# Splitting the expert weights during the mixing units instead of at the head of the expert phase

**Profiler page.** One profiled execution on the slowest core, in us unless ns is written; L12 is line 12 of the kernel. 1 busy time (PEld: TensorE's weight loads), 2 busy tenths in 40 slices (PEclk: granted clock), 3 DMA queues, 4 the chain that ended last, 5 costly groups with the idle time before them and its releaser, 6 DMA issues. The chain is left out here.

```text
span 1305.6 us, 24949 instructions
## 1 busy us (share of the span) xinstructions
PE 984.0 (75%) x8476; PEld 708.6 (54%) x8477; DVE 803.3 (62%) x2064; ACT 561.4 (43%) x1032; POOL 520.9 (40%) x377
## 2 busy tenths in 40 slices
PE   6879997777899988988340599999703369999970
PEld 6855554445578766787340366666503336666640
DVE  6845688885586878444579544444368854444436
ACT  4459885754644565543377133333201123332320
POOL 5830438156644344311268244444206023443420
PEclk9989998988889989999655699999955579999995
DMA  6313421303010000100275011111151011111116
GB/s 226 107 29 95 116 66 23 106 22 86 11 32 6 8 11 22 22 2 1 85 212 162 29 56 56 55 55 56 43 141 50 24 33 53 56 56 56 56 54 200
DMA packets 72115, 84.12 MB, mean 64 GB/s; under 512 B 47840, under 2 KB 52640, under 8 KB 71520
## 3 DMA queue, kind: packets, MB, share of 16 engines
q1 hardware_dynamic: 58016, 43.68, 12.1%
q0 software_dynamic: 8256, 22.56, 5.7%
q10 hardware_dynamic: 5760, 16.78, 4.4%
HBM read 56.45 MB, written 26.53 MB: 64 GB/s over the span
## 5 line engine op out<-in xcount | busy, mean ns | idle before, releaser
L1213 POOL DMA_INDIRECT y_d<-e_ys,e_target x86 | 84.9, 987 | 235.3 <-DVE e_ys L1538 235.3
L1398 ACT ACTIVATE e_gt_h<-ps 128x512 f16<-128x512 f32 x86 | 51.3, 597 | 227.9 <-PE ps L1301 227.9
L1291 PE MATMUL ps<-experts_hi,e_xt_h 128*128 x344 | 132.4, 385 | 0.7 <-ACT e_xt_h L1389 0.5
L1291 PE MATMUL ps<-experts_hi,e_xt_l 128*128 x344 | 132.3, 385 | 0.0
L1291 PE MATMUL ps<-experts_lo,e_xt_h 128*128 x344 | 132.2, 384 | 0.0
L1526 DVE SCALAR_TENSOR_TENSOR e_raw<-ps,e_raw 128x512 f32<-128x512 f32 x86 | 59.5, 692 | 110.1 <-PE ps L1291 110.1
L1204 POOL DMA_INDIRECT e_raw<-zn_d,e_token x86 | 84.2, 979 | 83.5 <-DVE e_target L1505 58.0
L1530 DVE TENSOR_TENSOR e_gt_l<-ps,e_gt_h 128x512 f16<-128x512 f32 x86 | 59.5, 692 | 66.6 <-ACT e_gt_h L1398 66.6
L1311 PE MATMUL ps<-experts_hi,e_gt_h 128*128 x344 | 93.8, 273 | 3.1 <-DVE e_gt_l L1530 3.1
L1311 PE MATMUL ps<-experts_hi,e_gt_l 128*128 x344 | 93.8, 273 | 0.0
L1311 PE MATMUL ps<-experts_lo,e_gt_h 128*128 x344 | 93.8, 273 | 0.0
(11 more groups left out here) (247 smaller groups left out, 3091.4 us busy)
## 6 DMA issues: line engine op xcount, KB each, us to landing
e_raw<-experts_dram ACTq DMA_DIRECT2D x24, 512.0 KB, 3.9
e_wide<-y_d SPq DMA_DIRECT2D x16, 576.0 KB, 4.7
t_xin<-x_dram SPq DMA_DIRECT2D x8, 864.0 KB, 4.6
gram_d<-g_gsb SPq DMA_DIRECT2D x128, 40.5 KB
g_gram<-gram_d SPq DMA_DIRECT2D x4, 1296.0 KB, 5.9
zn_d<-e_wide SPq DMA_DIRECT2D x16, 288.0 KB, 2.7
g_w_out<-rest_dram ACTq DMA_DIRECT2D x16, 256.0 KB, 2.7
w_d<-g_w_out SPq DMA_DIRECT2D x4, 648.0 KB, 3.0
```

What stands on the lines that cost most here:

```text
L1213: nc.gpsimd.indirect_dma_start(m.y_d, bass.IndirectOffsetOnAxis(ap=target[:, q:q + 1], axis=0), ys[q % 2][:], None).then_inc(scattered[q % ...
L1291: last = nc.tensor.matmul(m.ps[:, 2 * p + c, :], x, w[:, bass.ds(e * (KD * FE) + k * FE, FE)], start=(n == 0), stop=(n == 3 * KD - 1))
L1398: nc.scalar.activation(gt_h[:], m.ps[:, GT, :], ACT.Copy).then_inc(gt_hi, 1)
```

**Timings so far.**

| what | value |
|---|---|
| median of 3 runs | 1305.64 us (1301.66 to 1307.83) |
| time of the profiled execution | 1307.31 us (span 1305.6 us) |
| TensorE busy | 984.0 us (75%) |
| VectorE busy | 803.3 us (62%) |
| ScalarE busy | 561.4 us (43%) |
| GpSimd busy | 520.9 us (40%) |

**Computes.**

```python
h = patches(images) @ W_proj.T + b_proj + pos_emb
h = h + attn(layernorm(h))        # attn: x + (delta rule) @ Wo, then x + gelu(layernorm(x) @ W1 + b1) @ W2 + b2
z = layernorm(h); z0 = z
for _ in range(2):
    zn = rmsnorm(z) * norm_w
    scores = softmax(zn @ router_w)
    vals, idx = top_k(scores, 2); vals = vals / (sum(vals) + EPS)
    z = z + sum over the two experts e of vals[e] * ((silu(zn @ w1[e]) * (zn @ w3[e])) @ w2[e])
out = h + z
```

**Modification.** Split and store move into mixing units 4 to 7: the sync engine loads raw pieces into three staging slots (in buffers that the solved systems leave free), ScalarE writes the upper half, VectorE the lower one, and both go to DRAM as fp16. At the head of the expert phase ScalarE issues eight loads of 1.5 MB that bring all halves back. Besides, the last solved batch is cut differently into the units, the banks of the inner products are turned by two, the down products of the last units are cut in parts around other work, and GpSimd's first values come before one of its roots. The diff, cut to its core:

```diff
+        whole = lambda t: t[:].rearrange("p a b -> p (a b)")
+        e_raw = [whole(gram)[:, 0:PIECE], whole(gram)[:, PIECE:2 * PIECE], whole(square[2])[:, 0:PIECE]]
+        e_high, e_low = ([w[:, c * PIECE:(c + 1) * PIECE] for w in (whole(square[0]).bitcast(F16), whole(square[1]).bitcast(F16), whole(w_out))]
+                         for c in range(2))
+        E_UNITS = {4: (0, 3, 7), 5: (7, 10, 14), 6: (14, 17, 21), 7: (21, 24, 24)}
+        EARLY = 6
...
+        EARLY = 6
         BANKS = 4
+        inner_bank = lambda f: (f + 2) % BANKS
...
-            def feed_down(u):
+            def feed_down(u, j0, j1):
                 pe.wait_ge(y_taken, ONE + u)
                 pe.wait_ge(a_hi, ONE + u * FC + FC)
                 pe.wait_ge(a_lo, ONE + u * FC + FC)
...
-                for j in range(TPU):
+                for j in range(j0, j1):
                     terms = [x for f in range(FC) for x in passes(
                         at_h[:, f, j * TT:(j + 1) * TT], at_l[:, f, j * TT:(j + 1) * TT],
                         m.w2_hi[:, f * D:(f + 1) * D], m.w2_lo[:, f * D:(f + 1) * D])]
                     for i, (a, b) in enumerate(terms):
                         last = nc.tensor.matmul(fed_ps[:, j * D:(j + 1) * D], a, b, start=(i == 0), stop=(i == len(terms) - 1))
+                if j1 == TPU:
+                    last.then_inc(y_ready, 1)
+
+            def feed_down_last(u):
+                pe.wait_ge(y_taken, ONE + u)
+                for f0, f1 in ((0, EARLY), (EARLY, FC)):
+                    pe.wait_ge(a_hi, ONE + u * FC + f1)
+                    pe.wait_ge(a_lo, ONE + u * FC + f1)
+                    for j in range(TPU):
+                        for f in range(f0, f1):
+                            for i, (a, b) in enumerate(passes(at_h[:, f, j * TT:(j + 1) * TT], at_l[:, f, j * TT:(j + 1) * TT],
+                                                              m.w2_hi[:, f * D:(f + 1) * D], m.w2_lo[:, f * D:(f + 1) * D])):
+                                last = nc.tensor.matmul(fed_ps[:, j * D:(j + 1) * D], a, b, start=(j != 1 and f == 0 and i == 0),
+                                                        stop=(j != 0 and f == FC - 1 and i == 2))
                 last.then_inc(y_ready, 1)
 
             logits(0)
@@ -585,7 +611,7 @@
             for u in range(UNITS):
                 out_project(u)
                 if u >= 1:
...
-                    feed_down(u - 1)
+                    feed_down(u - 1, 0, TPU if u + 2 < UNITS else TPU - 1)
...
+                else:
+                    feed_down(u - 1, TPU - 1, TPU)
                 feed_up(u)
-            feed_down(UNITS - 1)
+            feed_down_last(UNITS - 1)
...
+            def expert_hi(t):
+                act.wait_ge(e_loaded[t % 3], 16 * (t // 3 + 1))
+                if t >= 3:
+                    act.wait_ge(e_stored[t % 3], 32 * (t // 3))
+                nc.scalar.activation(e_high[t % 3], e_raw[t % 3], ACT.Copy, scale=WS).then_inc(e_hi, 1)
+
             for u in range(UNITS):
+                if u in E_UNITS:
+                    for t in range(E_UNITS[u][0], E_UNITS[u][2]):
+                        expert_hi(t)
                 if u + 1 < UNITS:
                     heads(u + 1)
...
+            def expert_lo(t):
+                dve.wait_ge(e_hi, ONE + t + 1)
+                nc.vector.scalar_tensor_tensor(e_low[t % 3], e_raw[t % 3], WS, e_high[t % 3], ALU.mult, ALU.subtract).then_inc(e_lo, 1)
+
...
                 late = at_b == LATE and u >= 2
+                if u in E_UNITS:
+                    for t in range(E_UNITS[u][0], E_UNITS[u][1]):
+                        expert_lo(t)
                 residual(u)
                 if u == 0:
                     heads(1)
                 second_norm(u)
-                if late:
-                    at_b, at_k = solve(at_b, at_k, 2.5)
+                if u in E_UNITS:
+                    for t in range(E_UNITS[u][1], E_UNITS[u][2]):
+                        expert_lo(t)
                 if 1 <= u < UNITS - 1:
                     heads(u + 1)
+                if u + 2 >= UNITS:
+                    rows_over(u)
                 if u >= 1:
                     rows_done(u - 1)
-                rows_over(u)
+                if u + 2 < UNITS:
+                    rows_over(u)
                 if u >= 1:
                     last_norm(u - 1)
                 if late or u == 0:
-                    at_b, at_k = solve(at_b, at_k, 3.5)
+                    at_b, at_k = solve(at_b, at_k, 4.5)
                 feed(u)
                 if u == 0:
                     at_b, at_k = solve(at_b, at_k, 10.0)
                     assert at_b == LATE
                 elif at_b == LATE:
-                    at_b, at_k = solve(at_b, at_k, 5.5)
+                    at_b, at_k = solve(at_b, at_k, 6.5 if u < SOLVE_UNITS else 10.5)
                 assert u < SOLVE_UNITS or at_b > LATE
             rows_done(UNITS - 1)
             last_norm(UNITS - 1)
@@ -1074,12 +1123,32 @@
...
-            for u in range(6, UNITS):
-                load_unit(u)
+
+            def expert_in(t):
+                if t >= 3:
+                    sp.wait_ge(e_lo, ONE + t - 2)
+                sp.dma_start(e_raw[t % 3], m.experts[t]).then_inc(e_loaded[t % 3], 16)
+
+            def expert_out(t):
+                sp.wait_ge(e_lo, ONE + t + 1)
+                sp.dma_start(m.ehi_d[:, t, :], e_high[t % 3]).then_inc(e_stored[t % 3], 16)
+                sp.dma_start(m.elo_d[:, t, :], e_low[t % 3]).then_inc(e_stored[t % 3], 16)
+
+            for t in range(3):
+                expert_in(t)
+            for u, (t0, _, t1) in E_UNITS.items():
+                for t in range(t0, t1):
+                    expert_out(t)
+                    if t + 3 < PIECES:
+                        expert_in(t + 3)
+                if u + 2 < UNITS:
+                    load_unit(u + 2)
+            for p in range(3):
+                sp.wait_ge(e_stored[p], 32 * (PIECES // 3))
 
 
...
-SOLVE_UNITS = 4
+SOLVE_UNITS = 3
...
-            if first_round:
-                for t in range(PIECES):
-                    pool.wait_ge(w_split, 2 * t + 2 + stood(w_split))
-                    nc.gpsimd.tensor_tensor(m.experts_lo[:, t, :], raw[:, t % 3, :], m.experts_hi[:, t, :], ALU.subtract).then_inc(w_lo, 1)
-                pool.wait_ge(w_lo, PIECES + stood(w_lo))
...
-                pe.wait_ge(w_lo, PIECES + stood(w_lo))
+                pe.wait_ge(w_loaded, 16 * 2 * PARTS)
...
-            def bring(t):
-                if t >= 3:
-                    act.wait_ge(w_lo, t - 2 + stood(w_lo))
-                act.dma_start(raw[:, t % 3, :], m.experts[t]).then_inc(w_loaded[t % 3], 16)
-
-            def split(t):
-
-                act.wait_ge(w_loaded[t % 3], 16 * (t // 3 + 1) + stood(w_loaded[t % 3]))
-                nc.scalar.activation(m.experts_hi[:, t, :], raw[:, t % 3, :], ACT.Copy, scale=WS).then_inc(w_split, 1)
-                act.wait_ge(w_split, 2 * t + 1 + stood(w_split))
-                nc.scalar.activation(raw[:, t % 3, :], raw[:, t % 3, :], ACT.Copy, scale=WS).then_inc(w_split, 1)
-                if t >= 1 and t + 2 < PIECES:
-                    bring(t + 2)
-
             if first_round:
-                for t in range(3):
-                    bring(t)
+                n = PIECES // PARTS
+                for c in range(PARTS):
+                    for dst, src in ((m.experts_hi, m.ehi_d), (m.experts_lo, m.elo_d)):
+                        act.dma_start(dst[:, c * n:(c + 1) * n, :], src[:, c * n:(c + 1) * n, :]).then_inc(w_loaded, 16)
             for u in range(UNITS):
                 last = nc.scalar.activation(scratch[2][:], m.n1[:, u, 2 * D:3 * D], ACT.Square, accum_out=ss[:, u * TPU + 2:u * TPU + 3])
                 last.then_inc(sq_act, 1)
@@ -1373,16 +1424,8 @@
                 if u >= 2:
                     act.wait_ge(logit_ready, u - 1 + stood(logit_ready))
                 nc.scalar.activation(zt_h[u % 2][:], m.ps[:, 2 * (u % 2):2 * (u % 2) + 2, 0:UT], ACT.Copy).then_inc(zt_hi, 1)
-                if first_round:
-                    split(u)
-            if first_round:
-                for t in range(UNITS, PIECES // 2):
-                    split(t)
             act.wait_ge(shifted, 1 + stood(shifted))
             nc.scalar.activation(ex[:], ex[:], ACT.Exp).then_inc(exp_ready, 1)
-            if first_round:
-                for t in range(PIECES // 2, PIECES):
-                    split(t)
 
             def rows_in(q, p):
                 act.wait_ge(xt_ready, q + (1 + stood(xt_ready)))
...
+        m.ehi_d, m.elo_d = (dram(n, (128, PIECES, PIECE), F16) for n in ("ehi_d", "elo_d"))
```

More of the change, by code:

```diff
@@ L42 @@
 QS = 256.0
+PIECES = 24
+PIECE = 3 * E * KD * FE // PIECES
 ONE = 1
-DMA_SEMAPHORES = ("gathered", "scattered", "back", "stored", "out_stored", "small_stored", "w_stored", "w_loaded", "x_loaded", "loaded", "r_loaded")
```

(35 more changed lines are left out.)

**After the run.** New time over old: 1.0129, so slower.

The changed kernel takes 1322.38 us (median of 4 runs, 1317.87 to 1324.0) against 1305.2 us: slower, with a ratio of 1.0129 (95% interval 1.0107 to 1.015). The profiled execution took 1317.87 us, its span is 1315.7 us.

A forecast was written before the change was run, and what follows sets the result against it. In the first expert round TensorE was taken to wait for the routing, whose end VectorE's chain of small operations sets. 23 + 5 - 6 + 4 = 26 us saved gave about 1280 us, range 1262 to 1296.

The forecast's parts named there:

- The gain in the routing: First expert round, logits to targets: VectorE's chain loses GpSimd's interference, 7.0 us to the first comparison plus 15.9 us after, together 23 us saved.
- The charge for the mixing units: Mixing units 4 to 7, seven pieces a unit: 2 us lost in each of three units, 6 us.
- The norms: Ahead of the logits: 5 us saved as ScalarE's splits between the units' copies go, an allowance the rows don't carry.
- The orders: Split last down products and other mixing orders fill TensorE's waits and may return 4 us.
- The way to be slower: Staging holds heads about 8 us in units 4 to 6, loads delay normed rows' stores 15 us: 1315 us; chance slower 0.07.

**Why the prediction was wrong.**

The forecast was 1280 us, 26 us faster; measured were 1322.38 us against 1305.2. The main cause is the price of the weight pieces in the mixing units: with only the mixing orders of the change (solved batch cut differently, turned banks, down products in parts) and the weight split left where it was, GpSimd's root that opens the first routing stood at 627.42 us, with the pieces at 668.12. These 40.7 us, together with 7.0 us that the norms lost to the reload, outweigh the 23.8 us won in the routing and the 11.3 us won by the orders: 40.7 + 7.0 - 23.8 - 11.3 = 12.6 us, and the first gather of the tile loop indeed comes 12.7 us later (741.22 against 728.57 us).

**The gain in the routing: right.** The forecast was that VectorE's table building runs at the second round's pace once GpSimd no longer subtracts beside it, worth 23 us. From logits to targets it took 31.2 us instead of 55.0, 23.8 us less; the comparison went from 2.44 to 0.51 us. The Trainium skill's page "SBUF — State Buffer" (Who interferes with whom) says that a VectorE instruction with two SBUF inputs contends with a GpSimd instruction that reads SBUF; the rows agree, as far as the comparison, which has two, is concerned. In the kernel before, the comparison of 1024 columns beside it took 1.21 us where it began between two groups of subtractions (at 700.43, 706.28 and 712.13 us) and 3.13 us where it began while they ran (717.98 us). ScalarE's last copy had ended by then (717.59 us), so it is the subtractions and not the copies that stretch it.

**The charge for the mixing units: the step that failed.** The forecast charged 2 us for each of three units, 6 us in all, since the engines' busy shares left room; the pieces cost 40.7 us, in three parts.

- *Pieces four to seven, 27.8 us.* ScalarE has all seven copies in its program ahead of the next heads, and three slots. A slot's turn is a chain: in unit 5 VectorE's lower half ended at 543.14 us, the two stores and the load were issued by 544.04, and the next copy into that slot began at 549.69. Four such pieces put the first heads to 558.76 us, and TensorE's mixing product waited. With three pieces a unit, half of the weights left out, the three steps between units were 33.65, 35.94 and 27.23 us, as without pieces (33.43, 35.94, 27.23), against 42.90, 43.05 and 38.42 in the change. With a fourth slot and unchanged work the root came 10.2 us earlier and the time fell to 1309.17 us; so much is shown to be the slots' turn, the rest of the 27.8 us is not divided between turn and work. Part of it is TensorE's clock: behind its waits of 22.7, 5.4 and 8.6 us it worked at 0.50 (1.2 GHz) for some 17 us in all, and the same 826 matmuls of the three steps took 96.84 us (clock 0.81, 0.92 and 0.87) against 90.92 without pieces (0.95, 1.00 and 1.00), 5.9 us more. That ScalarE was busy 18.21 of 36 us was true and beside the point: the gap between one unit's feed-forward and the next heads is what the pieces had to fit into, and seven pieces through three slots don't.
- *The start in unit 4, 11.4 us.* The slots lie in buffers of the solved systems. VectorE ended the last solve at about 491.4 us, its store was issued at 491.39, the first pieces at 494.43, and ScalarE's first copy came at 498.21, after 19.27 us of idling. VectorE has three lower halves ahead of the residual, which therefore started at 502.97 us. With three pieces a unit this step kept its 56.40 us (45.05 without pieces); with unit 4 left empty it fell to 47.96 us, though eight pieces a unit then cost 35.3 us in units 5 to 7, and the total was 1316.1 us. The forecast did not follow this chain at all.
- *The rest, some 1.5 us*, is mostly the last step, from unit 7 to the root: 35.79 us against 33.89 without pieces. Eight issues of loads stand there ahead of ScalarE's squares; with those issued later the step took 33.77 us.

**The norms: a gain forecast, a loss measured.** The forecast allowed 5 us of gain there for ScalarE's removed splits. From the root to the logits it took 40.95 us instead of 33.92, 7.0 us more. The reload of 12.6 MB in 1152 packets of about 11 KB filled the DMA engines (share 1.0, 425 GB/s), and a store of normed rows, 288 KB in short rows, which otherwise lands in 2.7 us, took up to 18.5 us; VectorE waited 15.2 us for two of them. With the loads issued behind the norms, root to logits took 26.4 us, 7.5 less than before the change, and the kernel 1303.9 us, level with the kernel before. So the reload's hold on the stores cost 14.5 us (40.95 less 26.4), and without it the removed split gains 7.5 us. The allowance of 5 us was near that by luck, for its reason was not the one at work: it blamed ScalarE's splits between the units' copies, but what shrank were VectorE's own operations. One and the same group of three, first in the kernel before, beside GpSimd's subtractions, then with the loads issued late:

```profile
649.45 3.91 DVE L1430 SCALAR_TENSOR_TENSOR e_wide<-n,e_rms,norm_w 96x256 f32<-96x256 f32 x3
...
678.14 1.27 DVE L1473 SCALAR_TENSOR_TENSOR e_wide<-n,e_rms,norm_w 96x256 f32<-96x256 f32 x3
```

The last five such groups took 13.75 us before and 6.32 us then, 7.4 us less, which is nearly the whole gain. The Trainium skill's page "DMA: Bandwidth & Descriptors" (Queues, rings and completion order) says that each engine goes round its queues packet by packet; the slow landing, 18.5 instead of 2.7 us beside packets of 11 KB, agrees with that. Whether the length of the rows or the mere load does it was not separated.

**The orders: undervalued.** The allowance was 4 us; alone they brought the root 11.3 us forward and the kernel to 1294.34 us, a ratio of 0.9937 (0.9915 to 0.9959), although the step into unit 4, where the solve's longer slice stands, became 4.8 us longer. Which of the orders gained was not tested.

**The way to be slower was named**, with both mechanisms (heads held 8 us a unit, stores held 15 us) and 1315 us, but with a chance of 0.07. The rows to weigh it were at hand: three slots for seven pieces, and a measured 3.9 us for a load of this size.

The profiled execution of the change is the fastest of its four; the trace accounts for its 10.1 us (1315.7 less 1305.6: the 12.7 us at the first gather, less 2.5 us won behind it), not for the further 7 us by which the medians lie apart (17.2 us).

**What to carry to other kernels.**

Before work is moved into "idle" time of an engine, look at the one gap where its program order puts it, and reckon the work there as a chain: pieces beyond the number of staging slots came 2.5 to 2.9 us apart here, for store, reload and copy, and not 1 us apart as the copy alone would give. Buffers that come free late make the first such piece late, and whatever stands behind it in program order waits with it. A bulk reload that no one needs for 30 us should be issued behind the small stores that someone waits for now: that order alone was worth 18.5 us here (1322.38 against 1303.9).

**What the runs showed of the hardware that was not expected.**

With the reload issued late it ran at 418 to 430 GB/s at a DMA share of 1.0, while the loads of the pieces in the kernel before (660 to 700 us) ran at 192 GB/s at a share of 0.65, which would give 295 at a full share: a busy share read in one stretch did not give the rate of another. Whether row length or the stores beside them make the difference was not separated. And three extra copies and subtractions a unit, 3.1 us on ScalarE and some 3.6 on VectorE, changed steps of 27 to 36 us by at most 0.2 us, as long as their data lay ready.
